# 16-head attentions whose scores are formed twice, the second time with keys on partitions

### What is the reference?

```python
qh, kh, vh = split_heads(q, w_q), split_heads(k, w_k), split_heads(v, w_v)
score = einsum('bhqd,bhkd->bhqk', qh, kh) / sqrt(8)
score = where(mask == 0, -inf, score)      # layer 1: -1e9, and biases on q, k, v and the output
attn = softmax(score, axis=-1)
out = einsum('bhqk,bhkd->bhqd', attn, vh)  # then back to (b, s, 128)
out = einsum('bse,de->bsd', out, w_o) + b_o
x = x + tanh(g_xattn[layer]) * out
```

### Which lines change?

Per sample the scores are formed in all four banks, as 16 matmuls of 128 columns (one for each head, the masked queries as weights), and only their maxima are taken. The negated maxima of both samples are split into three bfloat16 parts, turned, and kept. Then mask and scores are formed again with keys on partitions, a small bfloat16 matmul for each head adds the negated maximum of each query, and one exponential of 512 columns per bank gives maps that the value matmuls read as they are. Queries now carry the head's mask where keys did. ORDERS and SPARES are new strings (226 fillers in place of 196). The diff, cut to its core (ORDERS, SPARES, buffer names and semaphore counts are left out):

```diff
-ACT_TURNED = (0, 2, 4, 6)
...
-        nm = pair("nm", 16)
+        nm = pair("nm", 32)
...
-        oTu = [o[:, 1024:1536] for o in oa]
-        qT = [g[:, 0:T] for g in gs]
+        oTu = [[o[:, 1024 + 512 * b:1536 + 512 * b] for b in range(G)] for o in oa]
+        qm = [a[:, 0:HQ * T].rearrange("p (j t) -> p j t", j=HQ) for a in qk]
+        kT = [a[:, HQ * T:(HQ + 1) * T] for a in qk]
...
@@ -317,85 +317,121 @@
             spare(pe, k, 3)
             pe.wait_ge(xnT_ok[k], xnT_ok.n(i, (XT_A0, XT_A1)[s]))
             pe.matmul(bank(k, 3)[:, 0:T], wq, xnT[k][:, :], start=True, stop=True).then_inc(q_ps[k], 1)
-            km = qk[k][:, 0:G * 512].rearrange("p (b n) -> p b n", b=G)
             v4 = va[k][:, 0:G * H * 32].rearrange("p (b h d) -> p b h d", b=G, h=H)
-
             mask = [mb0[k][:, cols(b)] if s == 0 else mb1[:, :] for b in range(G)]
-
-            def scores(p):
-                b, first = p // 2, 2 * (p % 2)
-                if p == 0:
+            last = 8 * s + 7
+
+            def scores(b):
+
+                if b == 0:
                     spare(pe, k, 2)
-                    pe.wait_ge(q_ok[k], q_ok.n(i, s))
-                    pe.wait_ge(k_ok[k], k_ok.n(i, s))
                     pe.wait_ge(v_ok[k], v_ok.n(i, s))
-                for c in range(2):
-                    if p:
-                        pe.wait_ge(p_ok[k], p_ok.n(i, 8 * s + 2 * p - 2 + c))
-                    pe.matmul(bank(k, c), identb[:, :], bc(mask[b], 1, HQ), start=True, stop=False, skip_group_check=True)
-                for c in range(2):
-                    rows = cols(first + c, 32)
-                    pe.matmul(bank(k, c), qT[k][rows, cols(b)], km[rows, b, :], start=False, stop=True,
-                              skip_group_check=True).then_inc(s_ps[k], 1)
-
-            def values(u):
-                b, g = divmod(u, 4)
-                if u == 4:
+                for g in range(HQ):
+                    if b == 0 and g == 3:
+                        pe.wait_ge(q_ok[k], q_ok.n(i, s))
+                    if b:
+                        pe.wait_ge(nm_ok[k], nm_ok.n(i, 8 * s + g))
+                    pe.matmul(bank(k, g), identb[:, :], bc(mask[b], 1, HQ), start=True, stop=False, skip_group_check=True)
+                for j in range(HQ):
+                    for g in range(HQ):
+                        rows = cols(g, 32)
+                        e = pe.matmul(bank(k, g)[:, cols(j)], qm[k][rows, j, cols(b)], kT[k][rows, cols(b)], start=False,
+                                      stop=True, skip_group_check=True)
+                        if j == HQ - 1:
+                            e.then_inc(s_ps[k], 1)
+
+            def masks(b):
+
+                for g in range(1, HQ):
+                    if b:
+                        pe.wait_ge(p_ok[k], p_ok.n(i, 8 * s + g))
+                    else:
+                        pe.wait_ge(nm_ok[k], nm_ok.n(i, 8 * s + 4 + g))
+                    pe.matmul(bank(k, g), mask[b], bc(identb[:, :], 1, HQ), start=True, stop=False, skip_group_check=True)
+
+            def turn_max():
+
+                spare(pe, k, 0)
+                pe.wait_ge(xn_ok[k], xn_ok.n(i, (XN_N0, XN_N1)[s]))
+                nb = bank(k, 0)[:, 0:128].bitcast(BF16)
+                for b in range(G):
+                    e = pe.transpose(nb[:, cols(b)], nparts[k][:, cols(b)], identb[:, :])
+                e.then_inc(xnT_ps[k], 1)
+
+            def turned_scores(b):
+
+                if b:
                     pe.wait_ge(ov_ok[k], ov_ok.n(i, 2 * s))
-                if g < 3:
-                    spare(pe, k, 3, 1)
-                pe.wait_ge(pT_ok[k], pT_ok.n(i, 8 * s + u))
+                else:
+                    pe.wait_ge(xnT_ok[k], xnT_ok.n(i, (XT_N0, XT_N1)[s]))
+                pe.matmul(bank(k, 0), mask[b], bc(identb[:, :], 1, HQ), start=True, stop=False, skip_group_check=True)
+                for g in range(HQ):
+                    rows = cols(g, 32)
+                    pe.matmul(bank(k, g), kT[k][rows, cols(b)], qm[k][rows, :, cols(b)], start=False, stop=False,
+                              skip_group_check=True)
                 for j in range(HQ):
-                    e = pe.matmul(bank(k, 3)[32 * j:32 * j + 32, cols(g)], v4[:, b, HQ * g + j, :],
-                                  PT[k][:, 512 * (u % 2) + 128 * j:][:, 0:128], start=True, stop=True,
-                                  tile_position=(0, 32 * j))
+                    for g in range(HQ):
+                        rows = cols(g, 32)
+                        e = pe.matmul(bank(k, g)[:, cols(j)], pick4b[rows, j:j + 1].broadcast_to((32, 128)), nmT[k][rows, cols(b)],
+                                      start=False, stop=True, skip_group_check=True)
+                        if j == HQ - 1:
+                            e.then_inc(s_ps[k], 1)
+
+            def values(b, g):
+                pe.wait_ge(p_ok[k], p_ok.n(i, 8 * s + 4 * b + g))
+                for j in range(HQ):
+                    e = pe.matmul(bank(k, 0)[32 * j:32 * j + 32, cols(g)], v4[:, b, HQ * g + j, :],
+                                  PP[k][:, 512 * g + 128 * j:][:, 0:128], start=True, stop=True, tile_position=(0, 32 * j))
                 e.then_inc(o_ps[k], 1)
 
             def turn_out(b):
 
-                n = 2 * b
-                spare(pe, k, n)
+                spare(pe, k, 1 + b)
                 pe.wait_ge(ov_ok[k], ov_ok.n(i, 2 * s + b))
                 for g in range(4):
-                    e = pe.transpose(bank(k, n)[:, cols(g)], oTu[k][:, cols(g)], ident)
+                    e = pe.transpose(bank(k, 1 + b)[:, cols(g)], oTu[k][b][:, cols(g)], ident)
                 e.then_inc(ot_ps[k], 1)
 
-            for u in range(10):
-                if u in (0, 2, 4, 6):
-                    yield
-                    scores(u // 2)
-                if 1 <= u < 9:
-                    yield
-                    pe_turn_map(pe, k, i, 8 * s, u - 1)
-                if u == 9:
-                    yield
-                    turn_out(0)
-                if u >= 2:
-                    yield
-                    values(u - 2)
+            yield
+            scores(0)
+            yield
+            scores(1)
+            for b in range(G):
+                yield
+                masks(b)
+                if b == 0:
+                    yield
+                    turn_max()
+                yield
+                turned_scores(b)
+                for g in range(HQ):
+                    yield
+                    values(b, g)
+            yield
+            turn_out(0)
             yield
             turn_out(1)
             yield
             pe.wait_ge(o_ok[k], o_ok.n(i, 2 * s))
-            spare(pe, k, 0)
+            spare(pe, k, 1)
             pe.wait_ge(o_ok[k], o_ok.n(i, 2 * s + 1))
             for b in range(G):
                 e = pe.transpose(bank(k, 0)[:, cols(b)], oa[k][:, cols(b)], ident)
             e.then_inc(xnT_ps[k], 1)
             yield
-            spare(pe, k, 1)
+            spare(pe, k, 3)
             if i + s == 0:
                 pe.wait_ge(s_rows, ROWS_STEPS)
-            start_bias(pe, bank(k, 1)[:, 0:T], ("bo0", "bo1")[s])
+            start_bias(pe, bank(k, 3)[:, 0:T], ("bo0", "bo1")[s])
             pe.wait_ge(xnT_ok[k], xnT_ok.n(i, (XT_O0, XT_O1)[s]))
             for b in range(G):
-                e = pe.matmul(bank(k, 1)[:, cols(b)], oT[k][:, cols(b)], wo, start=False, stop=True, skip_group_check=True)
+                e = pe.matmul(bank(k, 3)[:, cols(b)], oT[k][:, cols(b)], wo, start=False, stop=True, skip_group_check=True)
             e.then_inc(y_ps[k], 1)
 
...
             stage = (A0, A1)[s]
             yield
             act.wait_ge(k_ps[k], k_ps.n(i, s))
-            km = qk[k][:, 0:G * 512].rearrange("p (b j t) -> p b j t", b=G, j=HQ)
+            act.activation(kT[k], bank(k, 0)[:, 0:T], ACT.Identity, bias=0.0 if s == 0 else w("bk1")).then_inc(k_ok[k], 1)
+            yield
+            act_turned(act, k, i, (XT_A0, XT_A1)[s], 2)
+            yield
+            act.wait_ge(q_ps[k], q_ps.n(i, s))
             for j in range(HQ):
-                e = act.activation(km[:, :, j, :], b3(bank(k, 0)[:, 0:T]), ACT.Identity, scale=w("head4", j, j + 1),
-                                   bias=0.0 if s == 0 else bkm[:, j:j + 1])
-            e.then_inc(k_ok[k], 1)
-            yield
-            act_turned(act, k, i, (XT_A0, XT_A1)[s], 2)
-            yield
-            act.wait_ge(q_ps[k], q_ps.n(i, s))
-            act.activation(qT[k], bank(k, 3)[:, 0:T], ACT.Identity, scale=DH ** -0.5,
-                           bias=0.0 if s == 0 else bq1s[:, 0:1]).then_inc(q_ok[k], 1)
+                e = act.activation(qm[k][:, j, :], bank(k, 3)[:, 0:T], ACT.Identity, scale=w("head4", j, j + 1),
+                                   bias=0.0 if s == 0 else bqm[:, j:j + 1])
+            e.then_inc(q_ok[k], 1)
+
             def gather_out(b):
                 act.wait_ge(o_ps[k], o_ps.n(i, 8 * s + 4 * b + 3))
```

(166 more changed lines are left out.)

11 lines of the change are left out of this document (5 added, 6 removed), and 14 rows, old and new, of the table SPARES.

### Where does the old version spend its time?

One profiled execution on the slowest core, in us unless ns is written; L12 is line 12 of the kernel. 1 busy time (PEld: TensorE's weight loads), 2 busy tenths in 40 slices (PEclk: granted clock), 3 DMA queues, 4 the chain that ended last, 5 costly groups with the idle time before them and its releaser, 6 DMA issues.

```text
span 334.8 us, 6439 instructions; the slowest of 8 cores (324.8 to 334.8 us)
## 1 busy us (share of the span) xinstructions
PE 280.9 (84%) x2460; PEld 201.4 (60%) x2460; DVE 217.9 (65%) x717; ACT 170.3 (51%) x482; POOL 20.0 (6%) x30
## 2 busy tenths in 40 slices
PE   0679999989998899999969799789878787878676
PEld 0433445668775445577758698676746345666466
DVE  3337556699976665575964764133677877679984
ACT  1432676324235685577956785615453224434940
POOL 3000000000000000000000000000022100021000
PEclk9985599999999999999987999999979999997999
DMA  7999200000000000033874654641000000000001
GB/s 162 319 344 343 89 0 2 2 0 1 2 0 0 2 1 2 2 104 61 222 178 114 139 161 129 131 131 26 2 0 2 1 0 0 2 0 1 0 2 31
DMA packets 39693, 22.68 MB, mean 68 GB/s; under 512 B 33776, under 2 KB 37104, under 8 KB 39408
## 3 DMA queue, kind: packets, MB, share of 16 engines
q1 hardware_dynamic: 39664, 22.29, 24.6%
HBM read 16.25 MB, written 6.03 MB: 67 GB/s over the span
## 4 chain that ended last, share of the span: by engine, by line
PE 47%; DVE 27%; DMA 9%; ACT 8%; issue 4%; POOL 2%; SPq 2%; POOLq 0%; ACTq 0%; DVEq 0%
PE banks L338 5%; PE banks L402 5%; DMA w_sb<-weights 4%; PE banks L457 4%; PE banks L541 4%; PE banks L288 4%; ACT PP L814 3%; DVE nm L1157 3%; PE banks L335 2%; DMA gt<-sel_d 2%; PE banks L496 2%; PE banks L349 2%; PE banks L568 2%; DMA gt<-mix_d 1%; POOL mv L1721 1%
## 5 line engine op out<-in xcount | busy, mean ns | idle before, releaser
L814 ACT ACTIVATE PP<-banks,nm 128x128 f32<-128x128 f32 x196 | 55.1, 387 | 23.7 <-DVE nm L1157 13.7
L1157 DVE TENSOR_REDUCE nm<-banks 128x4 f32<-128x512 f32 (+1 forms) x50 | 33.0, 676 | 33.0 <-PE banks L338 29.2
L402 PE MATMUL banks<-w_sb,PP 128*128 128x128 f32 x192 | 31.4, 294 | 8.0 <-ACT PP L821 4.8
L288 PE MATMUL banks<-identb 128*128 128x256 bf16 x196 | 34.8, 285 | 2.3 <-ACT PP L972 0.9
L402 PEld LDWEIGHTS banks<-w_sb,PP 128*128 128x128 f32 x192 | 23.2, 150 | 16.1 <-ACT PP L821 6.6
L1721 POOL TENSOR_TENSOR mv<-mv,half 128x2 f32<-128x2 f32 x20 | 14.2, 709 | 271.0 <-DVE mv L1054 271.0
L288 PEld LDWEIGHTS banks<-identb 128*128 128x128 bf16 x196 | 18.4, 104 | 14.7 <-issue 8.2
L821 ACT ACTIVATE PP<-banks 128x512 f32<-128x512 f32 (+1 forms) x34 | 20.6, 616 | 6.3 <-PE banks L402 5.2
L457 PE MATMUL banks<-w_sb,qk 128*128 128x128 f32 x160 | 21.8, 277 | 0.7 <-DVE qk L1312 0.7
L457 PEld LDWEIGHTS banks<-w_sb,qk 128*128 128x128 f32 x160 | 20.0, 192 | 1.6 <-DVE qk L1312 1.2
L338 PE MATMUL banks<-qk,gs 32*128 32x512 f32 x64 | 20.9, 733 | 0.0
(11 more groups left out here) (283 smaller groups left out, 562.3 us busy)
## 6 DMA issues: line engine op xcount, KB each, us to landing
w_sb<-weights SPq DMA_DIRECT2D x1, 5599.0 KB, 32.1
w_sb<-weights SPq DMA_DIRECT2D x1, 2764.5 KB, 14.6
va<-v_d SPq DMA_DIRECT2D x4, 512.0 KB, 4.3
o_d<-oa SPq DMA_DIRECT2D x8, 256.0 KB, 3.5
va<-o_d SPq DMA_DIRECT2D x4, 512.0 KB, 4.2
pv_d<-PP SPq DMA_DIRECT2D x4, 256.0 KB, 2.9
oa<-pv_d SPq DMA_DIRECT2D x4, 256.0 KB, 3.9
v_d<-PP SPq DMA_DIRECT2D x2, 512.0 KB, 4.3
```

The costliest lines, as they stand in the source:

```text
L288: pe.matmul(bank(k, n)[:, cols(c, T)], identb[:, :], bc(identb[:, :], 1, G), start=True, stop=True, skip_group_check=True)
L402: e = pe.transpose(bank(k, 2)[:, cols(j)], P[k][:, 512 * (u % 2) + 128 * j:][:, 0:128], ident)
L814: e = act.activation(P[k][:, 512 * (u % 2) + 128 * j:][:, 0:128], bank_[:, cols(j)], ACT.Exp, bias=nm[k][:, m:m + 1])
L1157: e = dve.tensor_reduce(m, b3(scores[:, 0:maps * 128], maps), AX.X, ALU.max, negate=True)
```

### What were the times without the change?

| | before |
|---|---|
| three executions | 337.67, 338.56, 338.24 us |
| median | 338.24 us |
| span of the profiled execution, slowest core | 334.8 us |
| spans of the eight cores | 324.8 to 334.8 us |
| granted TensorE clock, median of each die | 0.979 and 0.969 |
| TensorE busy | 280.9 us (84%), 2460 matmuls |
| weight loads busy | 201.4 us (60%) |
| VectorE busy | 217.9 us (65%) |
| ScalarE busy | 170.3 us (51%) |
| chain that ended last | TensorE 47%, VectorE 27%, DMA 9%, ScalarE 8% |

### What was expected?

TensorE was taken to bound the attentions, though not fully: 32 us added against 21 removed, but shorter waiting, put at 3 us net gain in each of two stretches, 6 us in sum, gave 332.0 us, range 322 to 344.

### Faster or slower?

Change in run time: +2.1%.

The change made the kernel slower: 342.3 us (median of four executions, 341.2 to 343.7) against 338.4 us, a ratio of 1.0208 with a 95% interval of 1.0148 to 1.0269. On a second chip it was 1.0209 (1.0142 to 1.0277). The profiled execution took 343.38 us, with a span of 341.6 us on its slowest core. In some executions the cores of one die are granted a lower clock than the others and the time is some per cent longer; one of the four here (343.7 us) was such and is left out of the ratio.

A forecast was written before the change was run, and what follows sets the result against it.

The forecast's parts named there:

- the later stages keep their work: Stages behind the attentions: their work was taken as unchanged, with no time added or removed there.
- The gain in the attentions, 6 us: Two 42 us stretches where both lanes work through attention: 3 us net gain in each, 6 us in sum.
- far shorter waits: In the attentions, a group's round trip through the engines becomes two passes over four banks; real work displaces some fillers.
- TensorE gets 11 us more work: Over the four attentions, TensorE gets 32 us added against 21 us of turns removed, so 11 us more.
- the first scoring: Four attentions on TensorE: 18 us before, cut into 128-column matmuls with a weight load each, estimated 21 us.
- The second scoring: Four attentions on TensorE: four row groups at once, estimated 1.3 us where two took 1.11, 10 us added.
- the matmuls that add the maxima: Four attentions on TensorE: 128 bfloat16 matmuls that add the maxima, 5 us added.
- The 30 added fillers: Filler matmuls on TensorE, counted among the work added over the four attentions: 30 more, 5 us.
- The strongest rival: Attentions: short matmuls don't overlap, 256 records at 0.16 us cost 42 us, not 21; 345 us. Chance of slower: 0.30.
- ScalarE 26 us and VectorE 10 us less: Four attentions: fewer exponentials and no copies of turned maps; ScalarE loses about 26 us, VectorE about 10.
- the 0.80 from which the forecast started: Granted clock in the first attention stretch, about 16 to 58 us; taken to make non-overlapping short matmuls dearer yet.

### Why was the prediction right or wrong?

Forecast were 332.0 us and a faster kernel; measured were 342.3 us and a slower one, by 2.1%. The time lay within the range given (322 to 344 us), the direction was wrong.

**The main cause:** the lane orders chosen anew behind A1 lengthen a stretch in which no operation was changed. From the end of A1 to the end of the span, core 6 took 186.8 us before and 196.2 us after (medians of the eight cores: 186.7 and 196.8). With the new attention but the late orders and fillers of before, that stretch took 187.0 us on core 6 (median 189.4) and the kernel 332.6 us. With the same fillers and the new late orders the stretch took 204.0 us and the kernel 348.9 us on the same chip. With the old attention and the new late orders and fillers the stretch took a median of 198.2 us. The added fillers are not the cause: under the old orders they cost 3.8 us (336.4 against 332.6), and under the new ones the kernel is slower without them (348.9 against 342.3 and 343.4 us on two other chips). The lanes stand further apart, and where one works alone its serial chain leaves all engines waiting: between 175 and 205 us TensorE is busy 21.5 us where it was 27.3. That the orders cost the time is shown; that it is the distance between the lanes in them is read from the orders and the waits, and no run changed the distance alone.

The time is that of the slowest core, and there both parts are larger. A1 ended at 149.4 us before (core 5) and at 138.6 after (core 2), and the stretch behind it took 185.0 and 202.6 us. Some 6 us of the latter go with the granted clock, 0.93 where core 6 had 0.97.

**Step that failed: "the later stages keep their work".** This is true of the work: VectorE was busy 121.3 and 122.6 us behind A1, ScalarE 95.9 and 96.6. But the sum gave the later stages no term for their order, although the diff replaced every order string and both filler lists whole. That missing term was +9.4 us on core 6 (+10.1 between the medians), more than the whole gain.

**The gain in the attentions, 6 us: right in size, by two errors that cancel.** A1 ended 5.9 us earlier (142.9 to 137.0 us on core 6; 3.6 to 6.3 us earlier on seven cores, 12.3 on core 5). The forecast had more work for TensorE and far shorter waits. Measured on core 6 up to the end of A1, TensorE's busy time without fillers fell from 107.6 to 103.9 us, and fillers and idle time together only from 35.7 to 33.5. So more of the gain came from less work than from shorter waits, and that the size was met is luck. The kernel with the new attention and the old late orders took 332.6 us, close to the forecast 332.0. But on that chip the kernel before took 335.1 us in its one execution with a granted clock of 0.96 or more on every core, so the gain there was 2.5 us, and this closeness is chance too.

**TensorE gets 11 us more work: wrong in sign.** Up to the end of A1 its busy time fell from 121.7 to 112.6 us. Fillers are part of it (74 of them, 14.0 us, became 47, 8.7 us), so the rest fell by about 4 us, and this at a lower granted clock (0.93 for 1.00). The mis-sized term is the first scoring, estimated at 21 us over the four attentions. At full clock 16 short matmuls take 1.10 us, so 8 times that is 9 us. The second scoring was put at 1.3 us for four groups and took 1.07, and the matmuls that add the maxima at 5 us in all; they took 0.22 us per sample on the chain, so 1.8 us. The 30 added fillers were put into the attentions; they are behind them, and the attentions lost 27.

**The strongest rival, that the short matmuls don't overlap and the time is 345 us: refuted, though its time was nearly met by another cause.** Thirty-two records in 1.10 us are 34 ns each. Records of 128 columns over all 128 rows took 136 ns each (21.8 us for 160 in the kernel before). So four row groups work at once. The Trainium skill, TensorEngine Tiling (Array Packing), section Overview, says that a contraction of at most 32 rows allows up to four times the speed; these rows agree (136 / 34 = 4.0).

**ScalarE 26 us and VectorE 10 us less: right,** 24.4 and 9.3 us over the span. But neither was the bound, and the maxima became the new wait: TensorE stands until 36 us in A0 while VectorE takes sixteen maxima with constants between them. Between 16 and 58 us TensorE's granted clock was 1.00 before on seven cores (the 0.80 from which the forecast started was core 5's alone) and 0.84 to 0.88 after on all eight. What a reordering of the constants would give back was not tried.

### What carries over to other kernels?

A diff that replaces an interleaving of independent streams changes every stage that the interleaving touches. Give the unchanged stages a term of their own, and test it by joining the new part to the old order. Where two streams hide each other's latency, the distance between them is a resource: each stretch in which one runs alone shows its serial chain, and fillers in the waits hide it in the busy share, so look at idle time and fillers together. Matmuls of 32 rows on separate row groups could be cut short here at little cost: 34 ns a record against 136 ns for one over all 128 rows. And a size that comes out right proves no mechanism: compare work and waiting apart.

### What did the runs show of the hardware that was not expected?

The same program takes clearly different times on different cores, and the clock goes with it. The changed kernel on the second chip:

```profile
core 4: 333.5 us, clock 0.964
core 5: 343.4 us, clock 0.925
core 6: 333.3 us, clock 0.964
core 7: 342.5 us, clock 0.930
```

The time is that of the slowest core, so it carries this. In the first profile of the changed kernel the stretch behind A1 took 202.6 us on core 2 at a granted clock of 0.93 and 196.2 us on core 6 at 0.97; TensorE was idle 33.3 and 34.6 us in it, so the 6 us lie in its busy time. The kernel before has this as well: its core 5 had a granted clock of 0.80 between 16 and 58 us where its core 0 had 1.00. The 0.80 is a mean over time at 1.2 GHz (0.50 granted between 26 and 34 us) and at 2.4 GHz (1.00 from 42 us on).

In the first profile of the changed kernel, TensorE's clock was neither of the two levels in stage M0 on all eight cores, for 15 us on cores 0 to 3 and 5 us on cores 4 to 7; core 0, all instructions:

```profile
73.20:88.10 14.90, 13.64 (x77) 11.61 (x76) 13.05 (x45) 3.62 (x10) 0.00 (x0) 0.81 0.01 2
```

The profile of the same kernel on the second chip has nothing of the kind and is no faster (343.4 us), so it is not the cause of the loss. The kernel before has 1.00 on all eight cores in this stage (63 to 90 us, TensorE busy 25 of 27 us). The Trainium skill, TensorE: Matmul & The Clock Gate, Part 1, describes a peak-current limit that takes a whole die to 13/16 of the clock while three or more of its cores run dense matmuls; the 0.81 here agrees with that ratio (13/16 = 0.81). When it sets in, these runs don't show: in the kernel before, all eight cores had that much work for TensorE in this stage and kept 1.00.
